# A two-layer recurrence on TensorE: input terms injected for eight steps at once into banks of their own and copied by VectorE

### What does this kernel compute?

```python
def _rnn_layer(inp, W_ih, W_hh, b_ih, b_hh):
    pre = jnp.einsum('bsi,hi->bsh', inp, W_ih) + (b_ih + b_hh)
    h0 = jnp.zeros((inp.shape[0], W_hh.shape[0]), dtype=inp.dtype)

    def step(h, p_t):
        h = jnp.tanh(p_t + h @ W_hh.T)
        return (h, h)
    _, hs = jax.lax.scan(step, h0, jnp.swapaxes(pre, 0, 1))
    return jnp.swapaxes(hs, 0, 1)
...
h = _rnn_layer(x, W_ih_0, W_hh_0, b_ih_0, b_hh_0)
h = _rnn_layer(h, W_ih_1, W_hh_1, b_ih_1, b_hh_1)
return h @ fc_w.T + fc_b
```

### What was edited?

Two more PSUM banks (`terms`) take the injections of eight steps at once, half as many matmuls on 64 columns instead of 32. VectorE copies them by halves of four steps into the banks that the recurrence adds to: for layer 0 a plain copy, for layer 1 an addition of the summed bias, and it copies the states of layer 0 (`early`) that the injections of layer 1 read. One block of four quads is injected behind each of the steps 0 to 5, the input first; the outputs come in two halves, in steps 5 and 6; the last step has none. In a pass TensorE waits, besides the states, twice for VectorE (steps 0 and 6). Layer 0 runs 16 steps ahead of layer 1 instead of 8, and these are unrolled ahead of the loop.

```diff
...
-    LEAD = 2 * GROUP
-    SIDES = STEP_LOOP // GROUP
-    ROWS, HALF = STEP_LOOP * B, GROUP * B
+    ROWS = STEP_LOOP * B
+    HALF_STEPS = STEP_LOOP // 2
...
-        bias = sb("rnn_bias", [128, J, 2])
+        bias, bias_sum = sb("rnn_bias", [128, J, 2]), sb("bias_sum", [128, J, 1])
...
-        late = sb("late", [128, J, STEP_LOOP, B])
+        early, late = sb("early", [128, J, STEP_LOOP, B]), sb("late", [128, J, STEP_LOOP, B])
...
-        sums = [[t[:, 0:J * HALF].rearrange("p (j t b) -> p j t b", j=J, t=GROUP) for t in bank[2 * l:2 * l + 2]]
-                for l in range(2)]
+        by_step = lambda t, n: t[:, 0:J * n * B].rearrange("p (j t b) -> p j t b", j=J, t=n)
+        sums = [[by_step(t, HALF_STEPS) for t in bank[2 * l:2 * l + 2]] for l in range(2)]
+        terms = [by_step(t, STEP_LOOP) for t in bank[4:6]]
...
+        slot = lambda layer, s: sums[layer][s // HALF_STEPS][:, :, s % HALF_STEPS]
...
+        injected = [sem("injected0"), sem("injected1")]
+        opened = [sem("opened0"), sem("opened1")]
+        marked, staged, copied = sem("marked"), sem("staged"), sem("copied")
...
+            def load(group):
+                sp.dma_start(x[0:C].rearrange("c t b -> c (t b)"), block_cols(xt, group, ROWS)).then_inc(x_loaded, 16)
+            def store(group):
+                sp.wait_ge(fc_free, group + 3)
+                sp.dma_start(rows[bass.ds(group * ROWS, ROWS)], fc[:]).then_inc(stored, 16)
...
+                store(loop - 1)
+                sp.wait_ge(injected[0], loop + 4)
+                load(loop + 4)
...
+                            mm = pe.matmul(slot(layer, s)[QUAD * q:QUAD * q + QUAD, j], w_hh[layer][:, i, j, q],
+                                           former[:, i], start=False, stop=False, skip_group_check=True,
+                                           tile_position=(0, QUAD * q))
                 mm.then_inc(summed[layer], 1)
...
+            def inject(layer, j, weights, moving, start):
                 for q in range(QUADS):
...
-            def step(ahead, at, s1, x_side, loads, groups):
-
-
-                pe.wait_ge(h_ready[0], at + (ahead + 1))
-                recur(0, ahead)
-                if s1 is not None:
-                    pe.wait_ge(h_ready[1], at + (s1 + 1))
-                    recur(1, s1)
-                k = ahead % GROUP
-                behind = ahead - k - GROUP
-                if k == 0:
-                    pe.wait_ge(x_loaded[x_side], loads)
-                    for j in range(J):
-                        inject_x(ahead + GROUP, j)
-                if k in (1, 2) and behind >= 0:
-                    if k == 1:
-                        pe.wait_ge(biased, groups)
-                    for j in range(J):
-                        inject_state(behind, k - 1, j)
-
...
+                    mm = pe.matmul(terms[layer][QUAD * q:QUAD * q + QUAD, j].rearrange("p t b -> p (t b)"),
+                                   weights[:, q], moving.rearrange("p t b -> p (t b)"), start=start, stop=False,
+                                   skip_group_check=True, tile_position=(0, QUAD * q))
+                return mm
+            def inject_x(j):
+                mm = inject(0, j, w_x[:, j], x[:], j == 0)
+                if j == J - 1:
+                    mm.then_inc(injected[0], 1)
+            def inject_state(n):
+                i, j = divmod(n, J)
+                mm = inject(1, j, w_up[:, i, j], early[:, i], n == 0)
+                if n == J * J - 1:
+                    mm.then_inc(injected[1], 1)
+            def outputs(j):
+                for side in range(2):
+                    at = side * HALF_STEPS
+                    mm = pe.matmul(p_fc[at * B:(at + HALF_STEPS) * B, 0:C],
+                                   late[:, j, at:at + HALF_STEPS].rearrange("p t b -> p (t b)"),
+                                   w_fc[:, j], start=(j == 0), stop=(j == J - 1), skip_group_check=True,
+                                   tile_position=(0, at * B))
+                if j == J - 1:
+                    mm.then_inc(fc_mm, 1)
+            def steps(v, below, above):
+                for s in range(STEP_LOOP):
+                    if not above and s % HALF_STEPS == 0:
+                        pe.wait_ge(opened[0], v * 2 + (5 + s // HALF_STEPS))
+                    if below and not above and s == 0:
+                        pe.wait_ge(staged, v * 2 + 3)
+                    pe.wait_ge(h_ready[0], v * STEP_LOOP + (2 * STEP_LOOP + s + 1))
+                    recur(0, s)
+                    if above:
+                        pe.wait_ge(h_ready[1], v * STEP_LOOP + (s + 1))
+                        recur(1, s)
+                    if s == 0 and above:
+                        pe.wait_ge(opened[1], v * 2 + 2)
+                    if s == 0 and not above:
+                        pe.wait_ge(x_loaded, v * 16 + 64)
+                        pe.wait_ge(opened[0], v * 2 + 6)
+                    if s < J:
+                        inject_x(s)
+                    if s == J and below and not above:
+                        pe.wait_ge(staged, v * 2 + 4)
+                    if J <= s < J + J * J and below:
+                        inject_state(s - J)
+                    if s == J + J * J - 1 and above:
+                        outputs(0)
+                    if s == J + J * J and below:
+                        pe.wait_ge(opened[1], v * 2 + 3)
+                        if above:
+                            outputs(1)
...
             for j in range(J):
...
+                inject_x(j)
+            steps(-2, False, False)
+            steps(-1, True, False)
             with pe.Fori(0, LOOPS) as m:
...
+                steps(pe.snap(m), True, True)
+            pe.wait_ge(opened[1], LOOPS * 2 + 2)
...
+            dve.tensor_tensor(bias_sum[:], bias[:, :, 0:1], bias[:, :, 1:2], ALU.add).then_inc(zeroed, 1)
...
+            halves = [slice(0, HALF_STEPS), slice(HALF_STEPS, STEP_LOOP)]
+            def add_bias(v):
+                dve.wait_ge(stored, v * 16 + 16)
                 dve.tensor_tensor(fc[:], p_fc[0:ROWS, 0:C], fc_bias[0:ROWS], ALU.add).then_inc(fc_free, 1)
-            def set_bias(side):
-
-                term = lambda n: bias[:, :, n:n + 1].broadcast_to([128, J, HALF])
-                dve.tensor_tensor(sums[1][side].rearrange("p j t b -> p j (t b)"), term(0), term(1), ALU.add)\
-                   .then_inc(biased, 1)
-
-            dve.wait_ge(opened, 2)
-            for side in range(SIDES):
-                set_bias(side)
+            def keep_late(side):
+                dve.tensor_copy(late[:, :, halves[side]], h[1][:, :, halves[side]]).then_inc(copied, 1)
+            def keep_early(side):
+                dve.tensor_copy(early[:, :, halves[side]], h[0][:, :, halves[side]]).then_inc(staged, 1)
+            def open_x(side):
+                dve.tensor_copy(sums[0][side], terms[0][:, :, halves[side]]).then_inc(opened[0], 1)
+            def open_state(side):
+                part = halves[side]
+                dve.tensor_tensor(sums[1][side].rearrange("p j t b -> p j (t b)"),
+                                  terms[1][:, :, part].rearrange("p j t b -> p j (t b)"),
+                                  bias_sum[:].broadcast_to([128, J, HALF_STEPS * B]), ALU.add).then_inc(opened[1], 1)
+            def steps(v, below, above):
+                dve.wait_ge(h_ready[0], v * STEP_LOOP + (2 * STEP_LOOP + HALF_STEPS + 1))
+                dve.wait_ge(injected[0], v + 4)
+                open_x(0)
+                if below:
+                    dve.wait_ge(injected[1], v + 2)
+                keep_early(0)
+                if above:
+                    dve.wait_ge(h_ready[1], v * STEP_LOOP + (HALF_STEPS + 1))
+                if below:
+                    dve.wait_ge(opened[0], v * 2 + 7)
+                    dve.wait_ge(staged, v * 2 + 5)
+                    open_state(0)
+                if above:
+                    dve.wait_ge(fc_mm, v + 1)
+                    keep_late(0)
+                    add_bias(v)
+                dve.wait_ge(h_ready[0], v * STEP_LOOP + (3 * STEP_LOOP + 1))
+                keep_early(1)
+                open_x(1)
+                if above:
+                    dve.wait_ge(h_ready[1], v * STEP_LOOP + (STEP_LOOP + 1))
+                    keep_late(1)
+                if below:
+                    dve.wait_ge(x_loaded, v * 16 + 80)
+                    dve.wait_ge(opened[0], v * 2 + 8)
+                    dve.wait_ge(staged, v * 2 + 6)
+                    if above:
+                        dve.wait_ge(copied, v * 2 + 4)
+                        dve.wait_ge(fc_free, v + 2)
+                    open_state(1)
...
             def tanh(layer, n, s):
                 act.wait_ge(summed[layer], n + 1)
...
+                act.activation(h[layer][:, :, s], slot(layer, s), ACT.Tanh).then_inc(h_ready[layer], 1)
+            for n in range(2 * STEP_LOOP):
+                tanh(0, n, n % STEP_LOOP)
             with act.Fori(0, LOOPS) as m:
```

(113 more changed lines are left out.)

### What did one profiled run look like?

One profiled execution on the slowest core, in us unless ns is written; L12 is line 12 of the kernel. 1 busy time (PEld: TensorE's weight loads), 2 busy tenths in 40 slices (PEclk: granted clock), 3 DMA queues, 4 the chain that ended last, 5 costly groups with the idle time before them and its releaser, 6 DMA issues. The chain is left out here.

```text
span 4900.8 us, 593477 instructions
## 1 busy us (share of the span) xinstructions
PE 4510.4 (92%) x275028; PEld 3737.5 (76%) x275028; DVE 1901.7 (39%) x4639; ACT 1926.8 (39%) x7566; POOL 798.4 (16%) x624
## 2 busy tenths in 40 slices
PE   7988998999998899999999999999999999788888
PEld 6765665444444899999999999999999999655555
DVE  5755565888887111111111111111111111477776
ACT  3431111223232344444444444444444444455554
POOL 1113443222232000000000000000000000255555
PEclk9989999999999899999999999999999999888888
DMA  1110000000000000000000000000000000000000
GB/s 39 44 28 5 0 0 10 8 8 9 7 9 10 15 5 5 5 5 5 5 5 5 5 5 5 5 5 5 5 5 5 5 5 5 24 19 19 21 20 16
DMA packets 112033, 50.39 MB, mean 10 GB/s; under 512 B 100013, under 2 KB 100846, under 8 KB 111966
## 3 DMA queue, kind: packets, MB, share of 16 engines
q1 hardware_dynamic: 110222, 48.17, 4.4%
q10 hardware_dynamic: 1744, 1.28, 0.1%
HBM read 30.10 MB, written 19.27 MB: 10 GB/s over the span
## 5 line engine op out<-in xcount | busy, mean ns | idle before, releaser
L1022 PE MATMUL bank<-rn_h,rn_w_hh 128*32 128x8 f32 x200960 | 2409.1, 179 | 84.8 <-ACT rn_h L1147 78.0
L1022 PEld LDWEIGHTS bank<-rn_h,rn_w_hh 128*32 128x32 f32 x200960 | 2129.2, 111 | 120.0 <-ACT rn_h L1147 112.8
L1147 ACT ACTIVATE rn_h<-bank 128x16 f32<-128x16 f32 x6280 | 1157.6, 184 | 1464.2 <-PE bank L1022 1226.4
L1022 PE MATMUL bank<-rn_h,rn_w_up 128*32 128x32 f32 x25120 | 598.8, 201 | 0.0
L1135 DVE COPY rn_late<-rn_h 128x64 f32<-128x64 f32 x784 | 146.1, 186 | 1094.4 <-ACT rn_h L1147 1094.4
L1118 DVE TENSOR_TENSOR rn_fc<-bank,rn_fc_bias 64x64 f32<-64x64 f32 x393 | 85.2, 217 | 1205.5 <-PE bank L1050 1205.5
L1022 PEld LDWEIGHTS bank<-rn_h,rn_w_up 128*32 128x32 f32 x25120 | 433.7, 110 | 4.8
L164 POOL MEMSET n_minus_half<- 112x8 f32 x4 | 0.4, 105 | 2674.2 <-POOLq L946 2630.6
L783 PE MATMUL bank<-ec_w_down,ec_hT 128*112 128x512 f32 x896 | 403.4, 598 | 30.1 <-DVE ec_weighted L904 30.1
L783 PEld LDWEIGHTS bank<-ec_w_down,ec_hT 128*112 128x112 f32 x896 | 153.9, 177 | 251.8 <-issue 194.0
L1305 ACT ACTIVATE ep_m_hT<-bank,ep_m_b 128x448 f32<-128x448 f32 x448 | 250.2, 634 | 121.1 <-PE bank L1243 120.8
(11 more groups left out here) (184 smaller groups left out, 4577.9 us busy)
## 6 DMA issues: line engine op xcount, KB each, us to landing
rn_rnn_x<-normed_turned SPq DMA_DIRECT2D x787, 8.0 KB, 1.9
wa_x<-in_x SPq DMA_DIRECT2D x28, 448.0 KB, 4.5
normed_turned<-ec_xT_rnn SPq DMA_DIRECT2D x28, 224.0 KB, 2.7
rnn_out<-rn_fc SPq DMA_DIRECT2D x392, 16.0 KB
ep_rnn<-rnn_out SPq DMA_DIRECT2D x28, 224.0 KB, 2.7
out<-ep_result SPq DMA_DIRECT2D x28, 224.0 KB, 2.3
ec_w_down<-in_ffn_w_down SPq DMA_DIRECT2D x1, 512.0 KB, 3.8
rn_w_hh<-in_rnn_w_hh SPq DMA_DIRECT2D x2, 256.0 KB, 2.9
```

What stands on the lines that cost most here:

```text
L1022: return pe.matmul(dst.rearrange("p t b -> p (t b)"), weights, moving, start=start, stop=False, skip_group_check=True, tile_position=(0, Q ...
L1147: act.activation(h[layer][:, :, s % STEP_LOOP], sums[layer][s // GROUP % 2][:, :, s % GROUP], ACT.Tanh)\
```

### What were the times without the change?

| | before |
|---|---|
| time, median of 3 runs | 4908.9 us (4906.9 to 4910.9) |
| profiled execution, time and span | 4902.62 us, 4900.8 us |
| recurrent matmuls (L1022), first to last start | 1605.9 to 4216.7 us |
| PE busy, whole span | 4510.4 us, 92% |
| in 2500 to 2600 us: PE, ACT, DVE busy | 97.0, 44.6, 12.1 us |
| granted clock in 2500 to 2600 us | 1.00 |
| L1022 PE, state x w_hh, 128x8 | x200960, mean 179 ns |
| L1022 PE, state x w_up, 128x32 | x25120, mean 201 ns |
| L1022 PE, x x w_x, 128x32 | x12592, mean 201 ns |
| L1147 ACT tanh, 128x16 | x6280, mean 184 ns |

### What was predicted before the run?

The loop was taken as bound by a 0.75 us chain per step. Gains of 0.27 less 0.18 us a pass give 35 us over 392 passes; less 7 and 3 us, 25 us gained: 4884 us, range 4805 to 4965.

### Did it help?

New time over old: 1.290, so slower.

The changed kernel took 6332.0 us (median; 6324.3 to 6335.5) against 4909.6 us before: ratio 1.290, 95% interval 1.287 to 1.292. The forecast was 4884 us, 4805 to 4965.

A forecast was written before the change was run, and what follows sets the result against it.

The forecast's parts named there:

- the pace of a chain: Recurrence loop: first weight load to tanh 0.51 us, next step 0.24 us later, 0.75 us; less TensorE work alone gains nothing.
- at the turn, nearly free: Turn of the loop: VectorE's four operations end about when TensorE needs them, costing almost nothing.
- strongest contrary case: VectorE's chains block TensorE's queue 0.3 us a pass instead of 0.18, surplus unshrunk: about 4960 us; slower given 0.35.
- a longer fill: Before the loop: eight more layer 0 steps at 0.92 us, 7 us lost, plus some 3 us for straight-line code.
- straight-line code: Unrolled code of the longer fill: some 3 us lost beyond the 7 us of its eight extra steps.
- The last two steps: End of a pass: 0.44 us surplus, about 0.20 us recovered by fewer injection records and none in the last step.
- the wait in the seventh: Seventh step: TensorE waits for VectorE's state copy and bias addition, the outputs follow; estimated 0.14 us lost.
- The steps 1 to 4: Steps before the last two: 0.17 us surplus around the outputs, about 0.07 us recovered by half as many injection records.
- step 5: Sixth step of a pass, carrying both injection and outputs: 0.04 us estimated lost.
- The first step: Step after the turn: no loss entered, as VectorE's four operations were to end about when TensorE needs them.

### Why was the prediction wrong?

The main cause of the 1422 us is one wait that the prediction did not trace: the load of x stands behind the store of the outputs in SyncE's queue, and is issued only when the pass that needs it has begun. With nothing altered but the order of these two, load first, the kernel took 4891.4 us instead of 6332.0.

**What bounds the kernel before.** The prediction said that a step runs at the pace of a chain, 0.75 us from matmul over tanh to the next matmul, and that less work on TensorE alone gains nothing in most steps. This held: with the load first, TensorE's weight loads were busy for 2175 us of a stretch of 2400 us, against 2293 us before, and most steps still took 0.75 us.

**The step that failed: "at the turn, nearly free".** The prediction said that VectorE's four operations at the turn of the loop, between step 7 of one pass and step 0 of the next, end at about the moment TensorE needs them. It followed the states and the copies, but the last of the four operations also waits for the load of x, and the time of that load was never traced to its issue. Read backwards: TensorE's injection in step 0 waits for VectorE's addition; the addition for the load; the load, in a queue worked off in order, for the store ahead of it; the store for VectorE's bias on the outputs; and the outputs come in step 6. In one pass of the changed kernel's trace (us from its start; a pass makes eight steps, 0 to 7) the load so started at 2507.74, in step 0 of the next pass, though its buffer was free since step 1 of the former one, and VectorE could add at 2510.01. TensorE idled 2.36 us in that pass, and 925 us in all, 64% of the 1441 us between the two orders. That VectorE carries the wait matters little: with the wait moved to TensorE and the load left behind the store, the kernel still took 6231.6 us.

**The second part, the clock, was not in the forecast at all.** Its strongest contrary case, VectorE holding TensorE by 0.3 us a pass without any gain, was put at 4960 us and had no term for the clock. (Taken as worded, its terms give more: 392 x 0.3 = 118 us and 10 us of fill on 4909 us are 5037 us, already above the range.) An idle of 2.36 us a pass took the granted clock of the recurrence from 1.00 to 0.74 on the mean, alternating between 2.4 and 1.2 GHz; steps in the low stretches took 1.07 us instead of 0.75. The remaining 1441 - 925 = 516 us are put down to this: it is a difference and was not measured by itself, but it comes to 1.3 us a pass, four steps longer by 0.32 us. That a load which comes too late brings the clock down without the new form of the injections was seen in the kernel before: with its x load delayed so that TensorE idled 1.92 us a pass the clock was 0.88 and the time 5854 us, with 2.39 us 0.80 and 6185 us, in one run each. The Trainium skill, TensorE: Matmul & The Clock Gate, section Part 1: The HAM clock gate, names two states, 4/8 and 8/8, or 1.2 and 2.4 GHz, set by how busy the engine has been; the windows at 0.50 and 1.00 agree with these two, and the means in between are mixtures.

What stays open is the level. For nearly the same idle of about 2.4 us the kernel before stood at 0.80 and the changed one at 0.74. The changed one with a shorter idle, 1.79 us, stood at 0.73 in the first part of the recurrence and at 0.67 in the second, so neither the length of the idle nor the form of the kernel fixes it. What does was not separated. By itself the form costs no clock: without the long idle it ran at 1.00.

**The gains and losses that were forecast.** They can be judged with the load first, and there the total was nearly met, in part by luck. The sum said 25 us gained: 0.09 us a pass, 35 us in 392 passes, less 10 us for a longer fill. Measured were 18.8 us (4891.4 against 4910.2 us on the same chip). A mean pass took 6.55 us against 6.62, 0.07 us or 26 us in all. The recurrence as a whole, from its first to its last matmul, took 2594.1 us against 2610.8, so fill and end took back some 10 us, as forecast; no run separates the 3 us in it that were put down to straight-line code. Of the 0.07 us, by the mean starts of the steps over all 392 passes:

- The last two steps were to lose 0.20 us of surplus and take 0.14 us back for the wait in the seventh, 0.06 us net. They went from 1.96 to 1.85 us; the seventh alone took 0.85 us, so the wait cost about 0.10 us.
- The steps 1 to 4 gained 0.12 us, where 0.07 us was forecast, and step 5 lost 0.01 us, where 0.04 us was.
- The first step was put at nothing and cost 0.16 us (0.91 us instead of 0.75). In the pass that starts at 2511.23 in this kernel's trace VectorE's addition ends at 2511.96, TensorE injects at 2512.02 and begins step 1 at 2512.16, 0.93 us after step 0; the tanh that step 1 needs had ended at 2511.92. So even without the load the turn was not free. In 168 of the 392 passes the tanh itself came late, 0.65 us after the start of the step instead of 0.51, and the step took 0.89 us; why is not shown.

### What carries over to other kernels?

For each wait that a change adds or moves, follow it back to the instruction that issues what is waited for, and through everything ahead of that instruction in its queue; a wait on a DMA reads as harmless only when the issue is seen to come early. Here the load belonged ahead of the store, as its buffer was free six steps sooner. The Trainium skill, DMA: Bandwidth & Descriptors, section Rules for kernel authors, says to issue a DMA early and wait on its semaphore late; with the load issued 5 us ahead of VectorE's addition nothing waited for it, and issued behind the store all but 0.2 us of the 2.27 us from its issue to the addition were idle time of TensorE. And a periodic idle of about 2 us on TensorE should be priced with the clock that it costs, which came to between a quarter and nine tenths of the idle itself in these runs: 191 us on 753 us in the kernel before with an idle of 1.92 us a pass, 640 us on 700 us in the changed kernel with 1.79 us. Both are the time lost less the idle.

### What did the runs show of the hardware?

- A short but recurring idle is enough for the lower clock: 1.79 to 2.39 us of idle in passes of 9 to 10.2 us gave mean granted clocks of 0.67 to 0.88, each a mixture of 0.50 and 1.00, whereas idles of 0.2 to 0.3 us a pass left it at 1.00.
- The relation is not one of idle length alone: 2.36 us with a clock of 0.74 took 6332 us, 1.79 us with 0.67 to 0.73 still 6232 us. A shortened wait gave back 100 us where its idle alone was worth 925 - 700 = 225 us. In the second part of the recurrence it gave back nothing: passes of 10.2 us with either wait, the clock at 0.75 with the longer and 0.67 with the shorter.
- Half as many f32 matmuls with twice the moving columns take less time on TensorE, but not half: within a block of injections on 32 of the array's columns, from the start of the first record to that of the last, 16 records of 32 moving columns took 136 ns in the kernel before, 8 records of 64 columns 100 ns with the load first (medians over the input injections of each trace), a quarter less.
